# Turned attention scores with the masked keys as weights, and a new order of GpSimd's work

## The edit

The turned scores take the masked keys as the weights, head by head, and the plain queries as the moving operand, so that one matmul of 512 columns for each row group becomes four of 128 columns. In layer 0 only the first of the four that write a bank has the start flag. The masked queries, their buffers and their semaphore go. On GpSimd the masked keys of units 6 and 7 and the ternary casts stand earlier in the order.

```diff
-        Q4 = [sb(f"Qmasked{i}", [128, PER_ROW, 128]) for i in range(4)]
...
-            def mask_queries(u):
...
-                if unseen(pool, q_ready, u + 1):
-                    pool.wait_ge(q_ready, u + 1)
-                if unseen(pool, st_ps, PAIRS * (u - 3)):
-                    pool.wait_ge(st_ps, PAIRS * (u - 3))
-                pool.tensor_tensor(Q4[u % 4][:, :, :], Q[u][:, :].unsqueeze(1).broadcast_to([128, PER_ROW, 128]),
-                                   hmask.unsqueeze(2).broadcast_to([128, PER_ROW, 128]), ALU.mult
-                                   ).then_inc(q4_ready, 1)
...
-            spread_pick(); mask_queries(0); mask_queries(1); mask_keys(2); norm_eps(0, 3); mask_keys(3)
-            inverse_std(0, 3); rotate_k1(3); mask_queries(2); mask_queries(3); constants(5); norm_eps(1, 0)
+            spread_pick(); mask_keys(2); norm_eps(0, 3); mask_keys(3)
+            inverse_std(0, 3); rotate_k1(3); constants(5); norm_eps(1, 0)
...
-            gate_gap(2); rotated_k1(4); gate_weights(2); gate_picks(2); norm_eps(2, 2); with_bo(0); with_bo(1)
-            mask_keys(6); mask_queries(4); with_bo(2); inverse_std(2, 2); ternary_low(1); norm_eps(2, 3)
-            inverse_std(2, 3); mask_keys(7); mask_queries(5); mask_queries(6); ternary_high(0); ternary_high(1)
-            mask_queries(7); with_bo(3); norm_eps(3, 0); biased(0); inverse_std(3, 0); norm_eps(3, 1); biased(1)
+            rotated_k1(4); mask_keys(6); mask_keys(7); gate_gap(2); gate_weights(2); gate_picks(2); ternary_low(1)
+            norm_eps(2, 2); inverse_std(2, 2); with_bo(0); with_bo(1); ternary_high(0); with_bo(2)
+            ternary_high(1); norm_eps(2, 3); inverse_std(2, 3)
+            with_bo(3); norm_eps(3, 0); biased(0); inverse_std(3, 0); norm_eps(3, 1); biased(1)
...
             def scores_turned(u):
                 L, s = sequence(u)
-                if unseen(pe, q4_ready, u + 1):
-                    pe.wait_ge(q4_ready, u + 1)
...
-                for r in range(ROWS):
-                    pe.matmul(into[r], K[L][row_group(r), s, :], Q4[u % 4][row_group(r), :, :], start=(L == 0),
-                              stop=False, skip_group_check=True)
+                for j in range(PER_ROW):
+                    for r in range(ROWS):
+                        pe.matmul(into[r][:, j * 128:(j + 1) * 128], K4[u][row_group(r), j, :], Q[u][row_group(r), :],
+                                  start=(L == 0 and j == 0), stop=False, skip_group_check=True)
```

More of the change, by code:

```diff
@@ L268, in build @@
         q_ready = sem("q_ready")
-        q4_ready = sem("q4_ready")
         k_ps = sem("k_ps")
@@ L483, in mask_keys @@
                                    ).then_inc(k4_ready, 1)
-            def mask_queries(u):
-                if unseen(pool, loaded["c"], 16):
-                    pool.wait_ge(loaded["c"], 16)
-                if unseen(pool, q_ready, u + 1):
-                    pool.wait_ge(q_ready, u + 1)
-                if unseen(pool, st_ps, PAIRS * (u - 3)):
-                    pool.wait_ge(st_ps, PAIRS * (u - 3))
-                pool.tensor_tensor(Q4[u % 4][:, :, :], Q[u][:, :].unsqueeze(1).broadcast_to([128, PER_ROW, 128]),
-                                   hmask.unsqueeze(2).broadcast_to([128, PER_ROW, 128]), ALU.mult
-                                   ).then_inc(q4_ready, 1)
             def rotate_k1(j):
```

## The computation

```python
x = x + xattn0(layernorm(x), ctx, ctx)     # 16 heads of 8, rope, softmax over 128 keys
x = x + moe(layernorm(x))                  # 8 experts 128 -> 256 -> 128, the best 2 weighted
x = x + xattn1(layernorm(x), ctx, ctx)     # the same size, window of 64 keys back, biases
x = x + bitnet_ffn(layernorm(x))           # ternary weights, rows rounded to 8 bits, gelu
# x: (32, 128, 128) f32, ctx_1024: (32, 128, 128) f32

# in both attentions, for each sequence:
score = einsum('bhqd,bhkd->bhqk', qh, kh) * scale      # d = 8
attn = softmax(score, axis=-1)
out = einsum('bhqk,bhkd->bhqd', attn, vh)
```

## The kernel as it stood

| | |
|---|---|
| median of 3 runs | 113.1 us (112.32 to 114.04) |
| span of the profiled execution, slowest core | 110.7 us (cores 107.6 to 110.7) |
| TensorE matmuls busy | 99.0 us, 89% |
| VectorE busy | 72.0 us, 65% |
| ScalarE busy | 59.9 us, 54% |
| GpSimd busy | 51.2 us, 46% |
| GpSimd, masked queries (L492) | 8 of 1.04 us, 8.2 us |
| TensorE, turned scores (L753) | 64 matmuls, 9.0 us |

### Its profile

How to read it: one execution, slowest core, us unless ns; L and a number is a source line. 1 busy time by engine, 2 the same in 40 slices (tenths; PEclk the granted TensorE clock), 3 DMA queues, 4 the chain that set the end, 5 groups by cost and what they waited for, 6 DMA issues and landing times.

```text
span 110.7 us, 2904 instructions; the slowest of 8 cores (107.6 to 110.7 us)
## 1 busy us (share of the span) xinstructions
PE 99.0 (89%) x1095; PEld 70.0 (63%) x1096; DVE 72.0 (65%) x245; ACT 59.9 (54%) x149; POOL 51.2 (46%) x101
## 2 busy tenths in 40 slices
PE   6829999498999999999999999999979989798771
PEld 2226495166776889889999895686345548443440
DVE  5405599785875152618754758998983526999871
ACT  5004052638179756355265681362196387598970
POOL 8600377500915055695944446940899103462000
PEclk9985999999999999999999999999999999999998
DMA  1999999510000000000000000000000000000012
GB/s 49 166 308 302 323 322 270 143 40 3 6 0 0 6 3 3 0 0 6 0 0 0 0 0 6 0 3 0 6 0 6 0 6 0 0 3 0 0 29 72
DMA packets 2462, 5.75 MB, mean 52 GB/s; under 512 B 272, under 2 KB 1424, under 8 KB 2192
## 3 DMA queue, kind: packets, MB, share of 16 engines
q1 hardware_dynamic: 1872, 3.07, 9.7%
q10 hardware_dynamic: 576, 2.50, 8.1%
HBM read 5.30 MB, written 0.26 MB: 50 GB/s over the span
## 4 chain that ended last, share of the span: by engine, by line
PE 50%; DVE 20%; issue 9%; POOL 8%; DMA 6%; ACT 4%; SPq 0%; DVEq 0%; POOLq 0%; ACTq 0%
PE PS L869 12%; PE PS L884 11%; DVE nmax L1235 6%; DMA pack_b<-in_pack_b 6%; PE PS L721 4%; PE PS L780 4%; PE PS L753 3%; POOL Qmasked L492 3%; PE PS L654 2%; PE PS L671 2%; PE PS L608 2%; ACT P L1044 2%; DVE absmax L1421 2%; POOL fw1q L539 1%; PE PS L855 1%
## 5 line engine op out<-in xcount | busy, mean ns | idle before, releaser
L1235 DVE TENSOR_REDUCE nmax<-PS 128x8 f32<-128x1024 f32 x16 | 19.1, 1218 | 3.9 <-PE PS L721 3.8
L1085 ACT ACTIVATE hid<-PS,pack_f 128x128 f32<-128x128 f32 (+1 forms) x48 | 16.4, 402 | 8.7 <-PE PS L869 8.4
L1044 ACT ACTIVATE P<-PS 128x1024 f32<-128x1024 f32 x16 | 15.9, 1027 | 5.4 <-PE PS L761 5.4
L462 POOL TENSOR_SCALAR var_eps<-moments 128x1 f32<-128x1 f32 x16 | 3.6, 227 | 29.9 <-DVE moments L1175 29.8
L869 PE MATMUL PS<-xgT,pack_g 128*128 128x128 f32 (+1 forms) x96 | 16.7, 312 | 0.0
L884 PE MATMUL PS<-pack_h,hid 128*128 128x128 f32 x128 | 16.7, 276 | 0.0
L884 PEld LDWEIGHTS PS<-pack_h,hid 128*128 128x128 f32 x128 | 15.6, 192 | 0.2
L869 PEld LDWEIGHTS PS<-xgT,pack_g 128*128 128x128 f32 x96 | 13.8, 191 | 0.8
L721 PE MATMUL PS<-Kmasked,Q 32*128 32x512 f32 x64 | 9.1, 639 | 1.9 <-DVE nmax L1235 1.5
L471 POOL TENSOR_TENSOR rstd<-var_eps,minus_half 128x1 f32<-128x1 f32 x16 | 9.0, 569 | 0.6
L753 PE MATMUL PS<-Qmasked,K 32*128 32x512 f32 x64 | 9.0, 632 | 0.1
(11 more groups left out here) (175 smaller groups left out, 193.8 us busy)
## 6 DMA issues: line engine op xcount, KB each, us to landing
pack_h<-in_pack_h ACTq DMA_DIRECT2D x1, 1024.0 KB, 11.2
pack_g<-in_pack_g SPq DMA_DIRECT2D x1, 1024.0 KB, 17.2
pack_j<-in_pack_j ACTq DMA_DIRECT2D x1, 834.5 KB, 17.1
pack_i<-in_pack_i SPq DMA_DIRECT2D x1, 512.0 KB, 17.3
pack_b<-in_pack_b SPq DMA_DIRECT2D x1, 320.0 KB, 6.5
pack_e<-in_pack_e ACTq DMA_DIRECT2D x1, 320.0 KB, 7.6
pack_c<-in_pack_c ACTq DMA_DIRECT2D x1, 260.0 KB, 5.3
fb<-in_fb SPq DMA_DIRECT2D x1, 256.0 KB, 17.6
```

What stands on the lines that cost most here:

```text
L1044: act.activation(P[u % 4][:, 8 * p:8 * p + 8, :], bank("turned", u, p).rearrange("p (h q) -> p h q", h=8), ACT.Exp).then_inc(exp_ready, 1)
L1085: act.activation(hid[expert(g, e) % HID_BUFFERS][:, c, 0:n, :], bank("hid", g, e)[:, c * n * 128:(c + 1) * n * 128].rearrange("p (b q) -> ...
L1235: dve.tensor_reduce(nmax[:, u, 8 * p:8 * p + 8], bank("max", u, p).rearrange("p (h k) -> p h k", h=8), AX.X, ALU.max, negate=True).then_in ...
```

## On the chip

Run time went up by 1.0%.

Over 20 runs the changed kernel took 114.09 us (median, 113.09 to 115.41), the one before 113.11 us in the 20 runs beside it. Some executions are lengthened on one of the chip's two dies at a lower clock, so the ratio counts only the others: 1.0103, 95% interval 1.0075 to 1.0131. That is slower by about 1%, where a gain of 0.9 us was forecast. The kernel before was measured again beside the experiments, 29 and 23 times, and took 114.50 and 114.11 us there. Its own time moves from one set of runs to the next by as much as the change, so only ratios within a set are compared, and the changed kernel itself was measured in the first set alone.

What follows compares the result with a forecast made beforehand. TensorE was taken to set the time from 36 to 96 us. 113.1 us less 0.5 (turned scores) and 0.4 (VectorE beside a quiet GpSimd) gave 112.2 us, range 110.7 to 114.2 us.

Steps and rivals of the forecast that it cites:

- The two gains: 0.5 us from the turned scores of 8 units and 0.4 us from VectorE's work without GpSimd's masks beside it.
- with an unchanged order of work TensorE alone sets the time: From 36 to 96 us TensorE is almost never idle; GpSimd matters only where somebody waits for it.
- The new scores as fast as the weighted values: Turned scores: 32 small matmuls a unit take 1.01 us, like the weighted values, instead of 1.07; 8 units give 0.5 us.
- VectorE beside a quiet GpSimd: Second attention: without masks the normalisation at 79.06 us, 0.68 us long, runs faster, so TensorE waits less; 0.4 us gained.
- GpSimd's order: Masks delayed no turned scores; last masked keys fit 3.2 us idle before the gate's gap; moved casts give nothing by themselves.
- The strongest way to the other side: Turned scores: loads not hidden cost 1.9 us a unit, up to 6 us, ending near 118 us; over 2% slower: 0.13.

## Looking back

### Why the prediction was wrong

The forecast was 112.2 us, a gain of 0.9 us against 113.1, with a range of 110.7 to 114.2 us. Measured were 114.09 us against 113.11 (ratio 1.0103, 1.0075 to 1.0131), in the other direction. That it lies inside the range, near the upper end, is luck: no term of the forecast made the kernel 1% slower. Two things went wrong. The two gains came out as 0.05 us together instead of 0.9, and a cost of about 1 us came in that the forecast put at nothing: the supply of code.

- **The main cause, missing from the forecast: TensorE ran out of code.** The forecast counted columns streamed and weight loads, looked at TensorE only from 36 us on, and held that with an unchanged order of work TensorE alone sets the time. The new form needs 32 recorded matmuls and 32 loads a unit instead of 8 and 8. Counted from the turned scores of unit 0, TensorE therefore comes to its instruction 443 (as the trace records them: matmuls, loads and waits, from 0) after 6.6 us instead of 10.8 us. The first code piece of the run, 16 KB by DMA, starts 3.7 to 5.8 us behind the same scores, in the rush of the input loads, and in none of the eight profiled kernels did a core pass instruction 443 less than 2.15 us behind the start of this piece. In the profiled run three of eight cores stood idle there with their operands ready, for 0.3, 0.5 and 1.3 us; the last one lost 0.84 us by it. With the new form in units 0 and 1 but not 2 and 3 the kernel took 1.0064 of the time before, and four of eight cores stood, the slowest one 2.0 us. With the same number of small matmuls put into units 2 and 3 instead, it took 0.9989, and none stood. With the old form in the whole first attention it took 0.9988. With only the matmuls cut into four and GpSimd as before, it took 1.0166, and seven cores stood at the same instruction 443. No row names code as what is waited for; that it is, is read from the fixed count, the fixed distance behind the piece and the kernels with and without small matmuls ahead of it.
- **A stand of 2 us costs more than itself.** On the slowest core of the kernel with units 0 and 1 new, the granted clock fell to 0.50, which is 1.2 of 2.4 GHz, from about 28 to 31 us, after the engine had stood for 2.00 us at 24.3 to 26.3 us. The core lost 3.05 us in all (18.91 instead of 15.86 us between the turned scores of units 0 and 3). No core of the changed kernel's own profile shows this.
- **The new scores as fast as the weighted values, "1.01 us for 1.07 us, 8 units give 0.5 us": the sign was wrong.** The forecast took the pace from the weighted values, whose weight loads have 32 columns and not 128, and compared it with 1.07 us in the chain of waits. From start to start the turned scores went from 0.96 to 0.99 us, and on a core that doesn't stand, cutting the matmuls into four and nothing else adds 0.17 us between units 0 and 7 (72.43 against 72.26).
- **VectorE beside a quiet GpSimd, "0.4 us": right in kind, half in size.** The normalisation of x in the second attention went from 0.68 to 0.34 us. With only the matmuls cut into four, GpSimd's masks still running, the turned scores of units 4 to 7 lay 12.20 us apart, with the full change 11.98: 0.22 us. TensorE's wait for the copied x did not shrink (0.35 and 0.41 us), but the transpose ahead of it started 1.40 us behind unit 4's turned scores instead of 1.62. The Trainium skill ("GPSIMD Engine Reference", "Architecture") says that GpSimd shares its physical SBUF read and write port with VectorE; the normalisation, twice as long beside the masks, agrees.
- **GpSimd's order: right.** No turned scores had waited for a mask, the last masked keys went into its idle time, the gate's gap still waited for VectorE (0.37 us), and behind unit 7's turned scores, where alone the moved casts are used, the slowest cores take 20.3 us before and 20.4 us after.
- **The strongest way to the other side, 1.9 us a unit if a row group can't load while it multiplies, did not happen:** 0.99 us from start to start. (By the forecast's own figures eight units would have made 6.6 us, not 6.) The kernel got slower in another way.

What stays open. The first point is how much of the 1% the stands make up. The slowest core of the one profiled run of the change did not stand; its late start made it the slowest, and one stand of 0.84 us on one core in eight is too little for 1 us on the slowest. Over the 17 runs of the changed kernel that the ratio counts, the mean span of all cores was 109.62 us, and for the kernel before it was 109.55 and 109.78 us in the two later sets. The spans that belong to the 113.11 us are not on record, so part of the 1% may be a difference between executions and not between kernels. What is shown is that small matmuls ahead of instruction 443 make cores stand, and that the two kernels whose profiles show it on seven and on four cores are slower by 1.7% and by 0.6%.

The second point is why the piece comes so late. With the 1 MB load taken out of the rush its median start moved from 20.9 to 19.9 us, and the changed kernel then took 0.999 of the time of the kernel before with the same load taken out, though one core still stood for 1.6 us. On one core of that kernel, with TensorE's program unchanged, the piece started 1.0 us behind unit 0's turned scores, against 3.7 to 5.8 us in the change. The second piece of the kernel before starts when TensorE comes to its recorded instruction 462 to 473, on every core. If the first one too is asked for by TensorE's progress, which no run shows, most of its delay in the change lies behind the request. The Trainium skill ("DMA: Bandwidth & Descriptors", "Queues, rings and completion order") lets each DMA engine take turns between queues packet by packet, which would let code through amid the loads. The trace agrees in so far as the piece of the core that lost most was moved while packets of the loads were. The same section puts the refill of code on row 14; here code pieces ran on q14, of 8 KB, and on q8, of 16 KB, and it is q8 that grew from 9 to 10 with TensorE's program, and the measurement decides.

### What to carry to other kernels

Count instructions as well as columns. One wide matmul cut into many small ones can stream the same data at nearly the same pace (0.99 against 0.96 us here) and still lose, if the engine then uses up its code before the next piece arrives; in this case the late piece was moved among the input loads. The sign is a wait put down to "issue" that has no operand behind it, falls at the same instruction count on some cores and not on others, and lies about 2 us behind the start of a DMA row of kind "instruction". Look at all cores, since the slowest one need not show it. In this kernel the small form costs nothing that shows once the first piece has landed (in units 2 to 7 alone the kernel took 0.9989 of the time before), and should be kept out of units 0 and 1.

### What the runs showed of the hardware

- TensorE went on 2.2 to 2.4 us after the start of its code piece on every core that stood at instruction 443, in four kernels; the piece's transfer itself takes 0.9 to 1.1 us of that. One more core stood at instruction 699, 256 further, 2.3 us behind the start of the second piece. These two places thus lay 256 recorded instructions apart, and each piece is of 16 KB.
- Eight f32 loads in a row of 32 partitions by 128 columns, of 183 ns each, or 32 of them with their matmuls, are nearly hidden behind the four row groups' matmuls: 0.96 against 0.99 us.
- After TensorE had stood for 2.00 and for 2.37 us its granted clock was 0.50 for about 3 us; after 1.6 us, on two other cores, it stayed at 1.00.
- Apart from their start and these stands, the eight cores repeat a stretch of 72 us within 0.02 us in the kernel before, so a single profile separates small effects if it is read from an event inside the kernel and not from the span. Effects of under 0.1 us need a look at all cores: in two of the other kernels, two cores of eight differ from the rest by 0.09 us in the second attention.
